# Third layer's expert choice moved beside its attention, last layer's weights sent a layer earlier

### What does this kernel compute?

```python
# four layers; each: xn = layernorm(x); x = x + attention_n(xn) * silu(ffn_n(xn))
# third layer (number 2)
def _L2_attn_ref(x, W_qkv, b_qkv, ln_w, ln_b):      # x is (4, 256, 128) of each half
    # q, k, v = x @ W_qkv + b_qkv; scores = q @ k.T / sqrt(128), times a band of 32 keys / 32
    out = jnp.einsum('bij,bjd->bid', scores, v)
    return _layer_norm(out, ln_w, ln_b)

def _L2_ffn_ref(x, Wg, bg, We, be):
    gate = jax.nn.softmax(x @ Wg + bg, axis=-1)      # 8 experts
    topk_vals, topk_idx = jax.lax.top_k(gate, 2)
    # gate_sparse: the two kept, divided by their sum
    y = jnp.einsum('bsi,eoi->bseo', x, We) + be
    return jnp.einsum('bseo,bse->bso', y, gate_sparse)
# last layer (number 3): a Mamba block with its norms and an MLP (_L3_attn_ref),
# then two layers of windowed attention with rotary tables (_L3_ffn_ref)
```

### Which lines change?

The Route of the third layer becomes generators that yield between pieces, and is made ahead of the attention with its PSUM banks given as (3, 7). The attention's weighted sum goes to its bank 2, where v was, so that it uses banks 0 to 2 and 4 to 6. The three engines' code of both is woven, one piece of each in turn, with counts of empty turns. The last layer's buffers are allocated before the third layer's stages; its weights are sent at the third layer's start, and GpSimd's set-up (convolution, mask, rotary tables) is issued at the attention's start. Waits that stood ahead of the last layer's code stand with the instructions that need them.

```diff
 class Route:
-        self.logits = c.psum[:, 6, 0:n * EXPERTS].rearrange("p (n e) -> p n e", e=EXPERTS)
-        self.pe()
-        self.act()
-        self.dve()
+        self.logits = c.psum[:, banks[0], 0:n * EXPERTS].rearrange("p (n e) -> p n e", e=EXPERTS)
...
     def pe(self, pause=0, gap=0):
...
             m = pe.matmul(self.logits[:, j, :], self.xn[:, b, k * P:(k + 1) * P], self.gate, start=True, stop=True)
+            if k == BLOCKS - 1 and j < self.n - 1:
+                yield
         m.then_inc(self.logits_made, 1)
-        hold.wait_ge(self.step, self.weighed)
+        yield from blank(1 + pause)
...
 class Attention2:
-        for tile in (self.pe, self.act, self.dve):
-            weave(in_flight(tile, SEQS, 2, lead=6))
+        weave(in_flight(self.pe, SEQS, 2, lead=6), route.pe(pause=27, gap=3))
+        weave(in_flight(self.act, SEQS, 2, lead=6), route.act(lead=13, pause=23, gap=3))
+        weave(in_flight(self.dve, SEQS, 2, lead=6), route.dve(lead=9, pause=2, gap=12))
...
-        hold.wait_ge(self.masked, 2 * (b - 1))
+        hold.wait_ge(self.raw_kept, b - 1)
         for t in range(BLOCKS):
             m = pe.matmul(bank[2][:, t * P:(t + 1) * P], x[:, t * P:(t + 1) * P], w["w_v"], start=True, stop=True)
...
-        hold.wait_ge(self.raw_kept, b - 1)
         for t in range(BLOCKS):
             here = slice(t * P, (t + 1) * P)
-            m = pe.matmul(bank[3][:, here], v[:, here], own[:, here], start=True, stop=not t)
+            m = pe.matmul(bank[2][:, here], v[:, here], own[:, here], start=True, stop=not t)
...
 def layer2(...)
         w, loaded = attn_weights.load(layer_ctx)
         wf, ffn_loaded = ffn_weights.load(layer_ctx)
+        last.send()
+        route = Route(c, layer_ctx, xn, wf["w_gate"], wf["gate_bias_rows"], ffn_loaded, True, True, (3, 7))
         with ExitStack() as ctx:
             NormAll(c, ctx, x, xn)
             c.end_stage()
         with ExitStack() as ctx:
-            Attention2(c, ctx, xn, w, loaded, attn)
+            last.prepare()
+            Attention2(c, ctx, xn, w, loaded, attn, route)
             c.end_stage()
...
 class Attention3:
-        c.pe_hold.wait_ge(setup.conv_made, 1)
-        play(merged(mamba.pe(lambda u: self.normed[u % 2][:, :], lambda u: w["w_out"]), self.opening.pe(None),
+        play(merged(mamba.pe(self.mamba_input, lambda u: w["w_out"]), self.opening.pe(None),
...
-        play(merged(tables, mamba.pool(), self.opening.pool(), self.first.pool(), self.second.pool(), self.pool_residuals(),
+        play(merged(mamba.pool(), self.opening.pool(), self.first.pool(), self.second.pool(), self.pool_residuals(),
                     self.pool_mlps()))
...
+    def mamba_input(self, u):
+        self.c.pe_hold.wait_ge(self.setup.conv_made, 1)
+        self.c.pe_hold.wait_ge(self.first.done, u + 1)
+        return self.normed[u % 2][:, :]
...
+class Layer3:
+    def send(self):
+        for weights in self.weights:
+            weights.send()
+
+    def prepare(self):
+        self.setup.make(self.wf, self.ffn_loaded)
```

More of the change, by code:

```diff
@@ L170, in load, with allocate @@
     def load(self, ctx):
[L171 to L175, removed]
+        found = self.allocate(ctx)
+        self.send()
+        return found
+    def allocate(self, ctx):
+        self.tile = self.c.buffer(ctx, self.name, list(self.dram.shape))
+        self.loaded = self.c.sem(ctx, self.name + "_loaded")
+        return {name: self.tile[0:rows, at:at + cols] for name, (at, rows, cols) in self.place.items()}, self.loaded
+    def send(self):
+        self.c.sp.dma_start(self.tile[:, :], self.dram).then_inc(self.loaded, 16)
 class Constants:
@@ L346, with __init__ @@
 class Route:
-    def __init__(self, c, ctx, xn, gate, gate_bias, loaded, renormalise, whole_rows):
+    def __init__(self, c, ctx, xn, gate, gate_bias, loaded, renormalise, whole_rows, banks=(6, 7)):
+        self.banks = banks
         self.c, self.xn, self.gate, self.gate_bias, self.loaded = c, xn, gate, gate_bias, loaded
@@ L364, in __init__, with whole_bank, pe @@
         self.parts_turned, self.rows_made = signal("parts_turned"), signal("rows_made")
[L365 removed]
+        self.logits = c.psum[:, banks[0], 0:n * EXPERTS].rearrange("p (n e) -> p n e", e=EXPERTS)
         self.weighed = 21 + 3 * renormalise
[L367 to L369 removed]
     def rows_bank(self, b):
[L372 to L374 removed]
+        return self.c.psum[0:3 * EXPERTS, self.banks[b % 2], 0:SEQ // 2].bitcast(BF16)
+    def whole_bank(self, b):
+        return self.c.psum[0:EXPERTS, self.banks[b % 2], :]
+    def pe(self, pause=0, gap=0):
         c, pe, hold = self.c, self.c.pe, self.c.pe_hold
@@ L379, in pe @@
             m = pe.matmul(self.logits[:, j, :], self.xn[:, b, k * P:(k + 1) * P], self.gate, start=True, stop=True)
+            if k == BLOCKS - 1 and j < self.n - 1:
+                yield
         m.then_inc(self.logits_made, 1)
-        hold.wait_ge(self.step, self.weighed)
+        yield from blank(1 + pause)
         if self.whole_rows:
             for b in range(SEQS):
+                hold.wait_ge(self.step, self.weighed)
                 hold.wait_ge(self.whole_made, b - 1)
                 for k in range(BLOCKS):
-                    m = pe.transpose(c.psum[0:EXPERTS, 4 + b % 2, k * P:(k + 1) * P], self.prob[:, b * BLOCKS + k, :],
+                    m = pe.transpose(self.whole_bank(b)[:, k * P:(k + 1) * P], self.prob[:, b * BLOCKS + k, :],
                                      c.ident[:, :])
                 m.then_inc(self.prob_turned, 1)
-            for at in range(2):
-                c.bank_read[4 + at] = self.whole_made, SEQS - 1 + at
-        hold.wait_ge(self.step, self.weighed + 4)
+                yield
+            yield from blank(gap)
         for b in range(SEQS):
+            hold.wait_ge(self.step, self.weighed + 4)
+            if self.whole_rows:
+                hold.wait_ge(self.whole_made, SEQS - 1 + b % 2)
             hold.wait_ge(self.rows_made, b - 1)
@@ L397, in pe, with act @@
             m.then_inc(self.parts_turned, 1)
+            yield
         for at in range(2):
-            c.bank_read[6 + at] = self.rows_made, SEQS - 1 + at
-    def act(self):
+            c.bank_read[self.banks[at]] = self.rows_made, SEQS - 1 + at
+    def act(self, lead=0, pause=0, gap=0):
         c, act, hold = self.c, self.c.act, self.c.act_hold
+        yield from blank(lead)
         hold.wait_ge(self.step, 3)
         act.activation(self.prob[:, :, :], self.prob[:, :, :], ACT.Exp).then_inc(self.exp_made, 1)
+        yield from blank(1 + pause)
         if self.whole_rows:
@@ L407, in act @@
                 hold.wait_ge(self.prob_turned, b + 1)
-                act.activation(self.whole[:, b * SEQ:(b + 1) * SEQ], c.psum[0:EXPERTS, 4 + b % 2, :], ACT.Copy).then_inc(
+                act.activation(self.whole[:, b * SEQ:(b + 1) * SEQ], self.whole_bank(b), ACT.Copy).then_inc(
                     self.whole_made, 1)
+                yield
+            yield from blank(gap)
         for b in range(SEQS):
@@ L413, in act, with dve @@
                 self.rows_made, 1)
-    def dve(self):
+            yield
+    def dve(self, lead=0, pause=0, gap=0):
         c, dve, hold, step, n = self.c, self.c.dve, self.c.dve_hold, self.step, self.n
@@ L427, in dve @@
         dve.tensor_tensor(prob, self.logits, bias, ALU.add).then_inc(step, 1)
+        yield
         hold.wait_ge(step, 1)
         dve.tensor_reduce(total, prob, AX.X, ALU.max).then_inc(step, 1)
+        yield
         hold.wait_ge(step, 2)
         dve.tensor_tensor(prob, prob, wide(total), ALU.subtract).then_inc(step, 1)
+        yield
+        yield from blank(pause)
         hold.wait_ge(self.exp_made, 1)
         dve.tensor_reduce(total, prob, AX.X, ALU.add).then_inc(step, 1)
+        yield
         hold.wait_ge(step, 4)
         dve.reciprocal(inverse, total).then_inc(step, 1)
+        yield
         hold.wait_ge(step, 5)
         dve.tensor_tensor(prob, prob, wide(inverse), ALU.mult).then_inc(step, 1)
+        yield
         hold.wait_ge(step, 6)
         dve.tensor_copy(left, prob).then_inc(step, 1)
+        yield
         at = 7
@@ L875, in __init__ @@
         self.route = Route(c, ctx, xn, w["w_gate"], w["gate_bias_rows"], loaded, False, False)
+        for engine in (self.route.pe, self.route.act, self.route.dve):
+            play(engine())
         buf = lambda name, s=[P, SEQ]: [c.buffer(ctx, f"{name}{i}", s) for i in range(2)]
@@ L1103, in pe_fronts, with pe_front @@
         for u in range(self.units):
-            yield from self.pe_front(u, src(u))
-    def pe_front(self, u, src):
+            yield from self.pe_front(u, src)
+    def pe_front(self, u, src_of):
         c, pe, hold, w, H, slot, name = self.c, self.c.pe, self.c.pe_hold, self.w, self.halves, u % 2, self.name(u)
         plan, rows = self.plan, DT_AT + 8
-        hold.wait_ge(self.loaded, 16)
         for h in range(H):
@@ L1113, in pe_front @@
                 yield now
```

(62 more changed lines are left out.)

18 lines of the change are left out of this document (7 added, 11 removed).

### What did one profiled run look like?

One profiled execution on the slowest core, in us unless ns is written; L12 is line 12 of the kernel. 1 busy time (PEld: TensorE's weight loads), 2 busy tenths in 40 slices (PEclk: granted clock), 3 DMA queues, 4 the chain that ended last, 5 costly groups with the idle time before them and its releaser, 6 DMA issues.

```text
span 3848.7 us, 42297 instructions
## 1 busy us (share of the span) xinstructions
PE 2985.7 (78%) x15540; PEld 1362.8 (35%) x15618; DVE 2551.1 (66%) x2891; ACT 2009.9 (52%) x3612; POOL 1582.9 (41%) x965
## 2 busy tenths in 40 slices
PE   5799989855577877787676786888877888888876
PEld 2233333421222323222223632333235555455544
DVE  3888824389998888888885232667746666666553
ACT  1566641154467677677664210666635556555544
POOL 2221101124566676665665002444434444444342
PEclk6899989866688878788877977888879999999998
DMA  3222100111121112211211001000000000000000
GB/s 84 46 41 47 28 2 0 52 44 25 33 56 38 36 37 50 48 31 33 48 32 33 1 0 67 22 22 22 22 10 20 13 17 20 11 20 20 11 20 23
DMA packets 79740, 114.43 MB, mean 30 GB/s; under 512 B 16271, under 2 KB 49423, under 8 KB 78107
## 3 DMA queue, kind: packets, MB, share of 16 engines
q1 hardware_dynamic: 68268, 103.06, 11.0%
q0 software_dynamic: 11264, 8.66, 1.7%
HBM read 37.70 MB, written 17.33 MB: 14 GB/s over the span
## 4 chain that ended last, share of the span: by engine, by line
PE 45%; DVE 26%; ACT 13%; issue 7%; POOL 6%; DMA 2%; SPq 1%; POOLq 0%; DVEq 0%; ACTq 0%
DVE layer_mamba_state L1345 8%; PE psum L1121 4%; DVE psum L1333 4%; PE psum L1194 3%; PE psum L2602 3%; ACT layer_mamba_decay L1271 2%; PE psum L783 2%; PE psum L2164 2%; PE psum L913 2%; PE psum L2673 2%; PE psum L2633 2%; DVE layer_peak L724 2%; POOL layer_qk L2994 2%; DVE layer_v_between L2886 1%; PE psum L1207 1%
## 5 line engine op out<-in xcount | busy, mean ns | idle before, releaser
L1374 POOL TENSOR_TENSOR layer_mamba_state<-layer_mamba_state,layer_mamba_c 128x1024 f32<-128x1024 f32 x320 | 780.8, 2450 | 524.1 <-DVE layer_mamba_state L1345 517.9
L1345 DVE TENSOR_TENSOR_SCAN layer_mamba_state<-layer_mamba_decay,psum 128x1024 f32<-128x1024 f32 x320 | 731.4, 2286 | 41.7 <-ACT layer_mamba_decay L1271 10.3
L1194 PE MATMUL psum<-layer_mamba_state,two_to_one 128*64 128x512 f32 x1280 | 440.5, 780 | 97.4 <-DVE layer_mamba_x L1362 86.8
L1271 ACT ACTIVATE layer_mamba_decay<-layer_mamba_delta_wide,layer_weights 128x511 f32<-128x511 f32 x640 | 415.9, 711 | 51.3 <-DVE layer_mamba_state L1345 37.5
L1333 DVE TENSOR_TENSOR psum<-psum,layer_mamba_u_wide 128x1024 f32<-128x1024 f32 x320 | 393.1, 1229 | 39.5 <-PE psum L1155 18.0
L724 DVE TENSOR_REDUCE layer_peak<-psum 128x2 f32<-128x1024 f32 x256 | 308.4, 1220 | 99.4 <-PE psum L695 94.9
L796 ACT ACTIVATE layer_exps<-psum 128x1024 f32<-128x1024 f32 x256 | 256.0, 1023 | 153.6 <-PE psum L763 153.6
L2793 ACT ACTIVATE layer_p<-psum,layer_stats 128x128 f32<-128x128 f32 x512 | 180.9, 369 | 137.0 <-DVE layer_stats L2915 136.8
L2999 POOL TENSOR_TENSOR layer_p<-layer_p,layer_stats 128x512 f32<-128x512 f32 x128 | 132.7, 1041 | 253.9 <-DVE layer_stats L2922 253.6
L1281 ACT ACTIVATE layer_mamba_c<-psum 128x512 f32<-128x512 f32 x192 | 113.0, 589 | 226.5 <-PE psum L1155 226.2
L2986 POOL TENSOR_TENSOR layer_qk<-layer_qk,layer_v_between 128x1024 f32<-128x1024 f32 x64 | 150.7, 2354 | 191.3 <-DVE layer_v_between L2886 189.4
(11 more groups left out here) (366 smaller groups left out, 6058.8 us busy)
## 6 DMA issues: line engine op xcount, KB each, us to landing
layer_mamba_delta_wide<-layer_mamba_delta SPq DMA_DIRECT2D x160, 128.0 KB, 2.3
layer_mamba_u_wide<-layer_mamba_work SPq DMA_DIRECT2D x160, 128.0 KB, 2.4
layer_v_between<-layer_v SPq DMA_DIRECT2D x16, 512.0 KB, 4.3
qk_dram<-layer_qk_parts SPq DMA_DIRECT2D x16, 384.0 KB, 2.9
layer_q_rows<-qk_dram SPq DMA_DIRECT2D x96, 64.0 KB
layer_k_rows<-qk_dram SPq DMA_DIRECT2D x96, 64.0 KB
layer_v_between<-layer_v SPq DMA_DIRECT2D x16, 384.0 KB, 5.6
layer_weights<-weights_dram SPq DMA_DIRECT2D x1, 4147.0 KB, 12.4
```

The costliest lines, as they stand in the source:

```text
L1194: e = pe.matmul(c.psum[j * HALF:(j + 1) * HALF, self.sum_banks[h], :], c.two_to_one[:, :], self.state[i % len(self.state)][:, j, :], start ...
L1271: e = act.activation(decay[:, j, 1:SEQ], self.delta_wide[h][:, j, 1:SEQ], ACT.Exp, scale=rates[:, rate:rate + 1])
L1345: dve.tensor_tensor_scan(state, decay, self.fill.rearrange("p j t -> p (j t)"), 0.0, ALU.mult, ALU.add).then_inc(self.scanned, 1)
L1374: pool.tensor_tensor(state, state, self.both(self.c_wide[turn % self.C_BUFFERS][:, :]), ALU.mult).then_inc(self.multiplied, 1)
```

### How long did it take before?

| what | us |
|---|---|
| median of 3 runs (lowest, highest) | 3848.86 (3842.14, 3849.15) |
| the profiled execution's own time | 3850.03 |
| its span in the trace | 3848.7 |
| third layer: Attention2, from TensorE's first matmul to the next stage's first | 2118.1 to 2217.3 |
| Route of the third layer, to the first matmul of Ffn2's tiles | 2217.3 to 2256.3 |
| Ffn2's tiles, to the end of GpSimd's last update | 2256.3 to 2356.3 |
| issue of the last layer's weights, to TensorE's first matmul there | 2356.7 to 2378.9 |
| TensorE busy, share of span | 2985.7, 78% |
| VectorE, ScalarE, GpSimd busy | 2551.1, 2009.9, 1582.9 |

### What happened to the run time?

Change in run time: -1.2%.

| | us |
|---|---|
| before, median (lowest, highest) | 3846.76 (3842.14, 3849.15) |
| after, median (lowest, highest) | 3797.75 (3793.68, 3803.43) |
| ratio, 95% interval | 0.9875 [0.9856, 0.9894] |
| profiled execution after: its own time, its span | 3803.43, 3802.1 |

The kernel became 49.0 us faster by the medians. The two profiled spans differ by 46.6 us, and by stages these go as follows. The profiled execution after is the slowest of its four and the one with the lowest mean clock (0.857, the others 0.862 to 0.864).

What follows compares the result with a forecast made beforehand. Two serial stretches were taken to bound the kernel where the change acts: Route and the last layer's start. The terms -38.9 + 10 - 21.4 - 2 = -52 gave 3797 us, range 3784 to 3812.

Steps and rivals of the forecast that it cites:

- two serial stretches: Route ahead of the experts' tiles, 38.9 us, and the last layer's start, 21.4 us, both leave the path.
- Route's 38.9 us leave the path: Between attention and experts: Route holds back every experts' tile from 2217.34 to 2256.28; this stretch leaves the path entirely.
- The attention grows by 10 us, bounds 4 and 18: Third layer's attention: Route's work woven in lengthens the stage by 10 us, bounds 4 and 18.
- into stretches that are partly idle: Attention: about 13 us of TensorE, 12 of VectorE and 10 of ScalarE go there; TensorE idle some 23 of 99.
- One bank fewer costs nothing: Attention: no cost, as the sum already follows v's copy and v of two tiles on follows the raw copy.
- The last layer starts 21.4 us sooner, by sending its weights early: Last layer's start: TensorE, whose first matmuls need only x, starts at about 2357.5 instead of 2378.88; 21.4 us go.
- GpSimd's set-up runs where it was idle: Attention: GpSimd's set-up for the last layer runs in a stage where GpSimd was idle.
- 2 us from a warmer clock: Experts' first tiles and last layer's first norms: without the gaps they run nearer full clock, about 2 us less.
- The forecast's way to a slower kernel: Attention: woven pieces stall each of 8 tiles by 9 us, 72 against 62 taken away, about 3859 us; slower 0.02.

### Why was the prediction right, and where its sum was wrong?

The forecast was 3797 us, range 3784 to 3812; the kernel takes 3797.75 us against 3846.76 before. The main cause was forecast rightly: two serial stretches left the path. The choice of experts, 38.9 us in which the next stage's tiles waited for it, runs beside the attention, and the last layer's first norm no longer waits for its weights. With the choice put back as a serial run alone the kernel took 3822.51 us, so both parts carry about half (24.4 us for the last layer's start, 24.8 for the choice of experts, by medians). That the sum came within a microsecond is luck. It started from 3848.86 us and took 52 off; the median before is 3846.76, and 49.0 came off. In the profiled pair the forecast terms missed by some 12 us in all (8.6 in the attention, 2 of clock, 1.0 at the last layer's start), and 8.4 us that no term had came in their place: 6.0 in layers that aren't changed, and 2.4 by which the medians differ more than the profiles.

- **Route's 38.9 us leave the path: right.** They are gone, and the experts' tiles start 1.0 us after the attention's last norm output began.
- **The attention grows by 10 us, bounds 4 and 18: this term was mis-sized.** It grew by 18.6 us in the profiled execution, from 99.25 to 117.8, outside the bounds. The sizes of the added TensorE work were near: forecast 7 and 6 us at full clock, measured 8.2 for the logits and 6.5 for the transposes at a granted clock of 0.91 to 0.92. The step that failed is that the added work would go "into stretches that are partly idle". TensorE was idle for 20.8 us of the stage before (the forecast had some 23, from one window) and for 22.5 after. Each engine works in code order, so a piece of other work fills a wait only where it stands right ahead of it. The logit matmuls did that in part (idle 19.3 us with them alone), but the transposes brought waits of their own for ScalarE's copies (3.4 and 2.4 us) and the idle time rose again. At the clock of the kernel before (0.92), with the last layer's weights sent late, 14.8 us more of TensorE work made the stage 16.4 us longer. With the logit matmuls alone woven in, the stage took 105.9 us; with the softmax and the choice too, 106.0; with the transposes and copies, 117.8. So of 38.9 us that left the serial stretch, VectorE's part of about 11 cost 0.1 in the attention, the logits' 13.8 (they had run at half clock) cost 6.7, and the last 13.8 cost 11.8, or 9.6 at a like clock: weaving that last part in gained 2 to 4 us.
- **The size within that term hangs on the clock.** The same order of work took 111.4 us in an execution whose granted clock was 0.97 over the stage, 115.6 at 0.92 and 117.8 at 0.90. The growth was thus 12.2, 16.4 and 18.6 us against 10 forecast; only the middle one is at the clock of the kernel before (0.92). The last is outside the bounds, and it is from the slowest of the changed kernel's four executions. What the forecast left out is that the idle time stays on balance, and that the clock may fall in the denser stretch. Why it fell differently in the three isn't shown.
- **One bank fewer costs nothing: right.** With six banks and no choice beside it, the attention took 99.2 us.
- **The last layer starts 21.4 us sooner, by sending its weights early: right in size, and other steps would have given most of it.** From the third layer's last update to the first power of the opening norm it is 22.3 us less, and 20.4 are left at the end of the kernel. The forecast gave this to the early transfer as a whole. The change also sends the large block last and moves the waits to the instructions that need the weights. Sending the two small blocks first, with nothing else changed, took 10.0 us off in the trace (3834.11 us against 3846.0 by medians); moving the waits to their readers, with the large block still first, took off 5.2; both together 15.8. On top of both, sending the weights a layer earlier was worth 4.6. What it gives without them wasn't run, so the forecast mechanism isn't refuted; but most of the gain could be had without it.
- **GpSimd's set-up runs where it was idle: right.** The attention took 99.2 us with 8.46 us of it beside.
- **2 us from a warmer clock: missed.** The experts' first matmuls take 2.07 us for two in both kernels, their first 4 us are at 0.50 in both, and their first 26 us run at 0.86 after against 0.87 before. The attention, too, ends in a thin stretch (TensorE busy 2.57 of its last 4.9 us, at 0.70). In the last layer the first 11 us are at 0.50 in both, and the next 13 at 0.50 after against 0.62 before. Of the 22.3 us that the start gained 1.9 are lost by the end of the kernel; where wasn't followed.
- **6 us that no term had.** In the profiled pair the first two layers, whose code isn't changed, were 6.0 us shorter. Over eight profiles of kernels with the same code there, they took 2076.8 to 2089.6 us. The stretches that the change touches give 40.6 us in the traces; the medians differ by 49.0, and the rest isn't explained beyond that scatter.

The forecast's way to a slower kernel, pieces that stall each tile of the attention by 9 us, did not come: the stage grew by 2.3 us for each of its 8 tiles.

### What carries over to other kernels?

Weave a serial stretch into a busy stage by engine: here work of an engine that isn't the limit was nearly free (8.4 us of VectorE and 2.9 of ScalarE for 0.1), while work of the limiting engine came on top (14.8 us more of busy time made the stage 16.4 longer at a like clock). Don't count that engine's idle time as room before you know that the new piece stands right ahead of the wait it is to fill and brings no wait of its own. Where a layer starts with several transfers, send those that its first instructions need first, and put waits with their readers: here these two alone gave 15.8 of the 20.4 us that the whole change gave at the last layer's start.

### What did the runs show of the hardware?

- The granted clock fell while TensorE was busy. In the changed kernel TensorE was busy 11.44 of 11.90 us at 1.00, with weight loads for matmuls of 8 columns woven in, and the next 24 us had a clock of 0.65 with 21.31 us busy. In two other kernels with the same order of work there, each traced once, these 24 us had 0.86 and 1.00. The attention thus varied by 6.4 us, and TensorE's idle time in it not at all (22.44 to 22.46 us).
- Transfers of one queue landed nearly one behind another: 1344 KB after 16.8 us and 786 KB after 14.0 behind 4147 KB, and after 7.2 and 4.2 us ahead of them.
- 6.3 MB of weights landed beside the third layer's norms, where the DMA engines' mean busy share was 0.81 over 20 us, and the norms took 28.5 us as without them.
